# All value groups of a graph in the next turn, and x1 transposed into two banks, in a two-block graph kernel

## The chip, the cores and the metric

One Trainium2 chip, one core. The metric is the device time of one execution in microseconds (us), from the first to the last instruction with what lies around it. Three runs of the kernel before took 1785.26, 1789.31 and 1790.86 us: median 1789.31 us. TensorE (PE) multiplies into PSUM, VectorE (DVE) and ScalarE (ACT) read PSUM and SBUF, GpSimd (POOL) works on SBUF alone, SyncE (SP) issues all DMAs.

## The reference

32 graphs of 256 nodes with 384 features. Two blocks, each followed by an addition and a layer norm:

```python
for l in range(L):                                    # block 0, L = 2
    u = u_left * adj_tri + u_left * diag_mask + u_right * swapaxes(adj_tri, 1, 2)
    delta_exp_u = exp(u) * adj                        # u_left = h (h W_left^T)^T / sqrt(H), ...
    attention = delta_exp_u / (sum(delta_exp_u, axis=2) + 1e-10)
    h = relu(layer_norm(attention @ (h @ W_lin[l].T + b_lin[l]), ln_a[l], ln_b[l]))
x1 = layernorm(x + h)
q, k, v = 12 heads of x1 @ Wq + bq, x1 @ Wk + bk, x1 @ Wv + bv   # block 1
scores = q k^T / sqrt(32) + beta * adj, masked with -9e15 where adj is 0
out = layernorm(x1 + softmax(scores) @ v)
```

## The kernel before, in words

The kernel is software-pipelined over graphs: in one turn, block 0 of graph n = t + 1 ("gnn") runs beside block 1, the attention, of graph t ("gat"). Turns -1, 0, 30 and 31 are written out, turns 1 to 29 run in a loop. Each engine has its own hand-written order of steps, and semaphores counted per graph tie them together; `pe.wait_ge(sig[name], count(name, graph, k))` waits for the k-th event of that graph. Matrices of block 0 and the projections are split into a high and a low part (`_hi`, `_lo`), so that a product is three matmuls (L343 to L345).

TensorE's order in a turn: `project(0, 0)`, what is left of the last graph's heads, the other projections and bilinear forms of layer 0, the six transpositions of x1 (L480, one bank for each of three chunks), `query_key(0)`, the `context` steps of layer 0, `query_key(1)`, `query_key(2)`, values, the transposed hidden state (L469), then the twelve heads of graph t between the steps of layer 1: `head_scores` (L512), `head_transpose` (L377) two heads later. The heads share a ring of three PSUM banks (4 to 6), used in the order scores 0, scores 1, scores 2, transposed 0, scores 3, transposed 1, ...; a use waits until the one three places before it has been read. `wait_ring_free` is that wait (L370). So the transposition of head 7 waits for VectorE's maximum of head 8 (`heads(8)`, L1026).

The banks 0 to 3 are handed round in the order of the list `SHARED`; bank 7 (`PV_BANK`) takes the values. Four heads make a value group ("chunk"): `head_values(chunk)` multiplies the transposed probabilities of four heads, each with 32 columns of the array, sixteen matmuls 128x32 (L393); ScalarE copies the result (`copy_values`, L624), TensorE transposes it back (`transpose_values`, L402), VectorE divides by the sums (`read_values`, L795 and L802), GpSimd adds x1 (`add_x1`, L1203). Group 0 stands between the transposition of head 4 and the scores of head 7, group 1 behind the scores of head 11, group 2 in the next turn behind x1's transpositions. ScalarE copies the transposed heads into `probs_t` (L618), VectorE those of heads 0 and 2 (L1040); `probs_t` has five slots.

Other steps that the prediction touches: VectorE's `mask_scores` (L865, L869), `mask_exponentials` (L879, L883, L885), `context_row` (L894 to L899), `layer_scale` in `normalise_hidden` (L913, L915, then L922); ScalarE's `exponential` (L651); GpSimd's `roots` (L1226: a root for the norm), `split_x` (L1158, L1160: the next graph's x into high and low part, which `project(0, 0)` waits for) and `keep_x1` (L1211); SyncE's `stack` (L280: 36 DMAs that stack the heads' queries and keys, from VectorE's `query_key(0)` on), then the store and `load_xt` (L265).

Of the kernel before, what the change touches and what calls it, by code (L numbers as in the profile page):

```python
# [33 lines left out]
HEADS = 12  # L34
HD = D // HEADS
P = 128
# [16 lines left out]
    "x1t_filled": DC, "qkv_filled": DC + SC, "qk_filled": HEADS, "pt_filled": HEADS,  # L53
# [3 lines left out]
    "x1t_hi": DC, "qk_hi": 2 * DC, "p_done": HEADS, "pt_act": HEADS - len(PT_ON_VECTOR), "pvt_copied": DC,  # L57
# [4 lines left out]
    "masked_ready": 1, "amask_ready": 1, "x1t_lo": DC, "qk_lo": DC, "v_ready": SC, "max_done": HEADS,  # L62
    "pt_dve": len(PT_ON_VECTOR), "recip_ready": DC, "pv_read": DC, "z_ready": DC, "x1_kept": 1, "stats2_ready": 1, "var2_ready": 1, "out_ready": 1,
# [14 lines left out]
    + [("x1t", k, 1, "x1t_lo", k + 1) for k in range(DC)]  # L78
# [27 lines left out]
PT_SLOTS = 5  # L106
# [18 lines left out]
def two_block_kernel(nc, x, xt, adj, adjt, w_gnn, b_lin, ln_a, ln_b, ln_cols, w_qkv, bqk_cols, bv, beta, out):  # L125
    ctx = ExitStack()
    with ctx:
# [42 lines left out]
        pvt = sb("pvt", [P, S])  # L170
# [3 lines left out]
        last_values = sb("last_values", [P, SC, P])  # L174
# [67 lines left out]
        def ring(what, h):  # L242
            return psum[:, RING_BANK + RING_AT[what, h] % 3, :]

# [95 lines left out]
        def _(pe):  # L340
# [40 lines left out]
            def head_values(chunk, g):  # L381
# [7 lines left out]
                pe.wait_ge(sig["pv_read"], count("pv_read", g, chunk))  # L389
                for k in range(SC):  # L390
                    for quarter in range(HPC):
                        h = chunk * HPC + quarter
                        last = nc.tensor.matmul(psum[quarter * HD:quarter * HD + HD, PV_BANK, 0:S],  # L393
# [4 lines left out]
            def transpose_values(chunk, g):  # L398

                pe.wait_ge(sig["pvt_copied"], count("pvt_copied", g, chunk + 1))  # L400
                for i in range(SC):
                    last = nc.tensor.transpose(psum[:, PV_BANK, S + i * P:S + (i + 1) * P],  # L402
                                               pvt[:, i * P:(i + 1) * P], ident[:])
                last.then_inc(sig["pv_filled"], 1)

            def body(t, n, gat, gnn, more, older):
# [66 lines left out]
                def transpose_x1(k):  # L473
# [4 lines left out]
                    wait_shared_free(pe, "x1t", k, t, n, gat, gnn)  # L478
                    for s in range(SC):
                        last = nc.tensor.transpose(shared("x1t", k)[:, s * P:(s + 1) * P],  # L480
                                                   x1[:, s, k * P:(k + 1) * P], ident[:])
                    last.then_inc(sig["x1t_filled"], 1)

                def query_key(c):
# [6 lines left out]
                    for i in range(2):  # L491
                        for k in range(DC):
                            pe.wait_ge(sig["x1t_lo"], count("x1t_lo", t, k + 1))
# [813 lines left out]
```

## Time and profile before

| what | value |
|---|---|
| median of three runs | 1789.31 us |
| the profiled execution | 1789.24 us, span 1787.40 us, mean granted clock of TensorE 0.989 |
| busy in the span | PE 1740.3 us (97%), DVE 1395.1 (78%), ACT 1007.2 (56%), POOL 562.5 (31%) |
| DMA | 136.74 MB, 28.6% of the 16 engines' time |
| one steady turn | 53.63 us (25 of the 29 of turns 1 to 29), 54.2 to 54.3 us (4 of them) |

The profile is of one execution. Times in rows are microseconds from the start of the span. A turn repeats thirty times; the rows below are of the one from 433.22 to 486.85 us (from one `project(0, 0)` to the next) unless they say otherwise. Where a row groups instructions (x4, x16), the first number is the first one's start, the second the time from there to the last one's end. "SPq" is SyncE's DMA queue.

### The profile page before, as it was taken

How to read it: one execution, taken by the hardware profiler on the slowest of the kernel's cores; microseconds unless marked ns; L12 is line 12 of the kernel's file. 1: busy time of each engine (PE TensorE's matmuls, PEld its weight loads, DVE VectorE, ACT ScalarE, POOL GpSimd, SP SyncE). 2: the span in 40 equal slices, each digit the busy share in tenths (PEclk: the TensorE clock that was granted, in tenths of full speed). 3: DMA queues.
4: the chain of work that ended last, by engine and by line, in shares of the span. 5: the costliest groups of instructions: out<-in, count | busy, mean ns of one | idle time of the engine just before them, and what ended most of it. 6: DMA issues, size and time to landing. Idle time of an engine off the chain costs nothing.

```text
span 1787.4 us, 45614 instructions
## 1 busy us (share of the span) xinstructions
PE 1740.3 (97%) x13338; PEld 1637.8 (92%) x13338; DVE 1395.1 (78%) x4365; ACT 1007.2 (56%) x2860; POOL 562.5 (31%) x774
## 2 busy tenths in 40 slices
PE   7999999999999999999999999999999999999975
PEld 7999999999999999999999999999999999999964
DVE  4878778878778878778878778878778878778873
ACT  3356655556655566655566655566655566655554
POOL 2223233233233233223233323233233333233312
PEclk9999999999999999999999999999999999999987
DMA  5123332223332223232223232223232223232212
GB/s 180 42 66 89 78 83 64 71 70 88 79 82 64 70 69 91 76 85 61 70 72 91 76 85 59 71 72 91 76 81 62 71 73 91 76 81 62 71 47 71
DMA packets 132123, 136.74 MB, mean 77 GB/s; under 512 B 21632, under 2 KB 119680, under 8 KB 132096
## 3 DMA queue, kind: packets, MB, share of 16 engines
q1 hardware_dynamic: 132096, 136.41, 28.6%
q8 instruction: 14, 0.23, 0.0%
q14 instruction: 13, 0.11, 0.0%
HBM read 48.24 MB, written 12.58 MB: 34 GB/s over the span
## 4 chain that ended last, share of the span: by engine, by line
PE 92%; DVE 3%; issue 1%; SPq 1%; ACT 1%; DMA 1%; POOL 0%; DVEq 0%; POOLq 0%; ACTq 0%
PE psum L343 23%; PE psum L345 23%; PE psum L344 23%; PE psum L377 10%; PE psum L393 5%; PE psum L512 5%; PE psum L480 1%; PE psum L469 1%; SPq L280 1%; PE psum L402 1%; DVE scores_sb L1026 0%; DMA probs_sb<-w_gnn 0%; DVE e_hi_sb L883 0%; DVE w_lo_sb L823 0%; DVE u_sb L865 0%
## 5 line engine op out<-in xcount | busy, mean ns | idle before, releaser
L697 ACT ACTIVATE probs_sb<-scores_sb,neg_max_sb 128x256 f32<-128x256 f32 x768 | 382.0, 499 | 138.6 <-DVE neg_max_sb L1026 138.6
L1026 DVE CUSTOM_DVE_ANT_0 scores_sb<-psum,amask_sb 128x256 f32<-128x256 f32 x768 | 288.7, 419 | 113.2 <-PE psum L512 81.7
L343 PE MATMUL psum<-act_hi_sb,w_hi_sb 128*128 128x256 f32 x1152 | 337.0, 293 | 6.2 <-DVE w_lo_sb L823 5.6
L345 PE MATMUL psum<-act_hi_sb,w_lo_sb 128*128 128x256 f32 x1152 | 326.6, 284 | 0.0
L344 PE MATMUL psum<-act_lo_sb,w_hi_sb 128*128 128x256 f32 x1152 | 326.4, 283 | 0.0
L377 PE MATMUL psum<-ident_sb,probs_sb 128*128 128x128 f32 x1536 | 234.7, 279 | 6.8 <-DVE neg_max_sb L1026 4.3
L343 PEld LDWEIGHTS psum<-act_hi_sb,w_hi_sb 128*128 128x128 f32 x1152 | 220.4, 191 | 6.5 <-issue 6.5
L344 PEld LDWEIGHTS psum<-act_lo_sb,w_hi_sb 128*128 128x128 f32 x1152 | 220.7, 192 | 0.0
L345 PEld LDWEIGHTS psum<-act_hi_sb,w_lo_sb 128*128 128x128 f32 x1152 | 220.3, 191 | 0.0
L377 PEld LDWEIGHTS psum<-ident_sb,probs_sb 128*128 128x128 f32 x1536 | 175.5, 141 | 43.2 <-issue 15.4
L618 ACT ACTIVATE probs_t_sb<-psum 128x512 f32<-128x512 f32 x320 | 185.2, 589 | 44.5 <-PE psum L377 44.5
L686 ACT ACTIVATE qk_sb<-psum,bqk_col_sb 128x256 fp32r<-128x256 f32 x192 | 80.7, 472 | 196.2 <-PE psum L345 196.2
L1006 DVE SCALAR_TENSOR_TENSOR qk_sb<-psum,bqk_col_sb,qk_sb 128x256 fp32r<-128x256 f32 x192 | 84.1, 479 | 113.6 <-ACT qk_sb L686 106.3
L343 PE MATMUL psum<-x1t_hi_sb,w_hi_sb 128*128 128x256 f32 x576 | 166.6, 289 | 1.3 <-DVE x1t_lo_sb L997 1.3
L637 ACT ACTIVATE n_hi_sb<-psum 128x512 fp32r<-128x512 f32 x192 | 113.6, 592 | 95.9 <-PE psum L345 94.1
L345 PE MATMUL psum<-x1t_hi_sb,w_lo_sb 128*128 128x256 f32 x576 | 163.1, 283 | 0.0
L344 PE MATMUL psum<-x1t_lo_sb,w_hi_sb 128*128 128x256 f32 x576 | 163.1, 283 | 0.0
L512 PE MATMUL psum<-qk_stack_sb 96*128 96x256 f32 x768 | 156.4, 299 | 1.8 <-ACT probs_t_sb L618 1.5
L697 ACT ACTIVATION_READ_ACCUMULATOR probs_sb<-scores_sb,neg_max_sb 128x1 f32 x768 | 144.2, 188 | 0.0
L1158 POOL CAST act_hi_sb<-xt_raw_sb 128x768 fp32r<-128x768 f32 x32 | 29.2, 912 | 361.6 <-DMA xt_raw_sb<-xt 301.7
L853 DVE TENSOR_TENSOR n_lo_sb<-psum,n_hi_sb 128x512 fp32r<-128x512 f32 x192 | 128.6, 683 | 13.0 <-ACT n_hi_sb L637 9.5
L512 PEld LDWEIGHTS psum<-qk_stack_sb 96*128 96x128 f32 x768 | 120.9, 191 | 16.3 <-issue 14.8
(111 smaller groups left out, 4467.3 us busy)
## 6 DMA issues: line engine op xcount, KB each, us to landing
qk_stack_sb<-qk_sb SPq DMA_DIRECT2D x1152, 64.0 KB, 2.0
xt_raw_sb<-xt SPq DMA_DIRECT2D x32, 384.0 KB, 3.5
x_rows_sb<-x SPq DMA_DIRECT2D x32, 384.0 KB, 3.0
out<-o_sb SPq DMA_DIRECT2D x32, 384.0 KB, 2.7
adj_rows_sb<-adj SPq DMA_DIRECT2D x32, 256.0 KB, 2.7
adjt_rows_sb<-adjt SPq DMA_DIRECT2D x32, 256.0 KB, 2.6
scores_sb<-w_gnn SPq DMA_DIRECT2D x2, 576.0 KB, 6.6
probs_sb<-w_gnn SPq DMA_DIRECT2D x2, 576.0 KB, 8.1
```

The lines of the kernel that those rows point to most:

```text
L343: nc.tensor.matmul(dst, a_hi, b_hi, start=first, stop=False)
L344: nc.tensor.matmul(dst, a_hi, b_lo, start=False, stop=False)
L345: return nc.tensor.matmul(dst, a_lo, b_hi, start=False, stop=last)
L377: last = nc.tensor.transpose(ring("pt", h)[:, k * S + i * P:k * S + (i + 1) * P], probs[:, h % 3, i, k * P:(k + 1) * P], ident[:])
L393: last = nc.tensor.matmul(psum[quarter * HD:quarter * HD + HD, PV_BANK, 0:S], v[:, k, h * HD:h * HD + HD], probs_t[:, h % PT_SLOTS, k, :], ...
L512: last = nc.tensor.matmul(ring("qk", h)[:, i * S:(i + 1) * S], qk_stack[0:3 * HD, chunk % 2, slot, 0, i * P:(i + 1) * P], qk_stack[0:3 * H ...
L618: nc.scalar.activation(probs_t[:, h % PT_SLOTS, :, :].rearrange("p k s -> p (k s)"), ring("pt", h), ACT.Copy).then_inc(sig["pt_act"], 1)
L637: nc.scalar.activation(n_hi[:, f, :], bank, ACT.Copy).then_inc(sig["proj_hi"], 1)
L697: last = nc.scalar.activation(probs[:, k % 3, i, :], scores[:, k % 3, i, :], ACT.Exp, bias=neg_max[:, k, i:i + 1], scale=-1.0, accum_out=p ...
L853: nc.vector.tensor_tensor(lo, bank, hi.bitcast(F32), ALU.subtract).then_inc(sig["proj_lo"], 1)
L1006: last = nc.vector.scalar_tensor_tensor(qk[:, c, 3 * i, :], shared("qk", c)[:, i * S:(i + 1) * S], bqk_col[:, i * DC + c:i * DC + c + 1], ...
L1026: last = nc.vector.tensor_tensor_reduce(out=scores[:, h % 3, i, :], in0=ring("qk", h)[:, i * S:(i + 1) * S], in1=amask[:, i, :], scale=-1. ...
```

## The change

`head_values` and `transpose_values` of all three groups of a graph stand in the next turn, behind x1's transpositions and behind `query_key(0)`; in the last turn the old places are kept (`if not gnn`). `probs_t` has twelve slots. Groups 0 and 1 take the two halves of bank 7, group 2 a place in the round of shared banks, the one that the third bank of x1 had. ScalarE copies the three groups one after the other into rows of `scores` that are free then, VectorE reads them in one go ahead of `query_key(0)`, into `new_values`. GpSimd keeps the whole of x1 in `o` (768 columns instead of 256) and adds the values in one addition of 768 columns, behind `roots(0)`, instead of three of 256. x1 is transposed into two banks (four and two transpositions), and evacuated by two instructions per engine instead of three. The transposition of head 9 and its copy move to the start of the next turn, to those of heads 10 and 11.

```diff
-    + [("x1t", k, 1, "x1t_lo", k + 1) for k in range(DC)]
+    + [("x1t", g, 1, "x1t_lo", 1 + g) for g in range(2)]
+    + [("pv", 0, 1, "pv_read", 0)]
-PT_SLOTS = 5
+PT_SLOTS = HEADS
+        def values_at(chunk):
+            if chunk < 2:
+                return psum[:, PV_BANK, chunk * S:(chunk + 1) * S]
+            return shared("pv", 0)[:, 0:S]
+        def with_bank(chunk, g):
+            return chunk + 1 if g_is_last(g) else max(chunk + 1, 2)
...
@@ TensorE @@
                 if older:
-                    transpose_values(1, t - 1)
-                    head_transpose(HEADS - 2, t - 1)
-                if older:
-                    head_transpose(HEADS - 1, t - 1)
+                    for h in range(HEADS - 3, HEADS):
+                        head_transpose(h, t - 1)
...
                 transpose_x1(0)
                 transpose_x1(1)
-                transpose_x1(2)
                 if older:
+                    head_values(0, t - 1)
+                    head_values(1, t - 1)
+                    wait_shared_free(pe, "pv", 0, t, n, gat, gnn)
                     head_values(2, t - 1)
                 query_key(0)
                 if older:
-                    transpose_values(2, t - 1)
+                    for chunk in range(DC):
+                        transpose_values(chunk, t - 1)
...
                 transpose_head(4)
-                if gat:
+                if not gnn:
                     head_values(0, t)
...
                 transpose_head(5)
-                if gat:
+                if not gnn:
                     transpose_values(0, t)
...
                 head_scores(11)
-                if gat:
+                if not gnn:
+                    transpose_head(9)
                     head_values(1, t)
-                transpose_head(9)
...
@@ ScalarE @@
                 exponential(0, 1)
                 if older:
-                    copy_values(2, t - 1)
+                    for chunk in range(DC):
+                        copy_values(chunk, t - 1)
                 split_exponential(1)
...
@@ VectorE @@
                 def opening():
-                    if older:
-                        read_values(1, t - 1)
                     shift_rows()
...
                     first_weight(3)
+                    if older:
+                        for chunk in range(DC):
+                            sums_inverted(chunk, t - 1)
+                        for chunk in range(DC):
+                            read_values(chunk, t - 1)
                     query_key(0)
-                    if older:
-                        read_values(2, t - 1)
...
                     heads(10)
-                    if gat:
+                    if not gnn:
+                        sums_inverted(0, t)
                         read_values(0, t)
...
@@ GpSimd @@
+            def add_x1(g):
+                pool.wait_ge(sig["x1_kept"], count("x1_kept", g, 1))
+                pool.wait_ge(sig["pv_read"], count("pv_read", g, DC))
+                nc.gpsimd.tensor_tensor(o[:], o[:], new_values[:], ALU.add).then_inc(sig["z_ready"], 1)
...
-                nc.gpsimd.tensor_copy(o[:, :, cols], x1[:, :, cols]).then_inc(sig["x1_kept"], 1)
+                nc.gpsimd.tensor_copy(o[:], x1[:]).then_inc(sig["x1_kept"], 1)
...
-                if older:
-                    add_x1(t - 1, 1)
                 if gat:
                     inverse_root(mv, root, t, "var_ready", LAYERS + 1, "var_shifted", "root_ready")
                 mask_exponentials()
-                if older:
-                    add_x1(t - 1, 2)
                 roots(0)
                 if older:
+                    add_x1(t - 1)
                     last_root(t - 1)
                     normalise_out(t - 1)
                 if gnn and more:
                     split_x(n + 1)
                 if gat:
                     keep_x1(t)
-                    add_x1(t, 0)
                 roots(1)
```

The program is also built with `dynamic_dma_scratch_size=1024`, which makes room in SBUF.

## Rows read from the trace of the kernel before

**Rows 1.** Busy time by stretch: stretch, length, PE, PEld, DVE, ACT, POOL, clock, DMA.

```profile
433.22:486.85 53.63, 53.61 (x417) 50.62 (x416) 43.02 (x137) 31.07 (x89) 17.58 (x24) 1.00 0.28 76
```

**Rows 2.** Waits of TensorE: us in total, times, longest us.

```profile
PE psum L377 <- DVE neg_max_sb L1026: 4.3, 7, 1.3
```

**Rows 3.** Timeline of TensorE around `context(1, 0)`: start, length, instruction, idle before.

```profile
480.66 0.40 PE L512 MATMUL psum<-qk_stack_sb 96*128 96x256 f32 x2
480.90 0.60 PE L377 MATMUL psum<-ident_sb,probs_sb 128*128 128x128 f32 x4
...
481.58 0.34 PE L343 MATMUL psum<-lin_hi_sb,e_hi_sb 128*128 128x386 f32 x1
...
482.47 0.34 PE L345 MATMUL psum<-lin_hi_sb,e_lo_sb 128*128 128x386 f32 x1
482.78 0.66 PE L377 MATMUL psum<-ident_sb,probs_sb 128*128 128x128 f32 x4
```

**Rows 4.** Timeline of TensorE around value group 0.

```profile
474.93 0.65 PE L377 MATMUL psum<-ident_sb,probs_sb 128*128 128x128 f32 x4
475.51 1.07 PE L393 MATMUL psum<-probs_t_sb,v_sb 128*32 128x256 f32 x16
...
476.85 0.34 PE L343 MATMUL psum<-n_hi_sb,act_hi_sb 128*128 128x384 f32 x1
```

**Rows 5.** Timeline of TensorE around value group 1, to the next turn's projection.

```profile
484.58 0.60 PE L377 MATMUL psum<-ident_sb,probs_sb 128*128 128x128 f32 x4
...
487.06 0.28 PE L344 MATMUL psum<-act_lo_sb,w_hi_sb 128*128 128x256 f32 x1
```

**Rows 6.** The line of the value groups: duration ns min/median/max, first and last start.

```profile
L393 PE MATMUL psum<-probs_t_sb,v_sb x1536: 376/379/637, 100.1 to 1775.8; 128*32 128x256 f32 x192
```

**Rows 7.** Timeline of VectorE from `heads(6)` to the end of `heads(8)`.

```profile
475.16 0.42 DVE L1026 CUSTOM_DVE_ANT_0 scores_sb<-psum,amask_sb 128x256 f32<-128x256 f32 x1 [0.86 <-PE psum L512]
...
477.19 0.42 DVE L1026 CUSTOM_DVE_ANT_0 scores_sb<-psum,amask_sb 128x256 f32<-128x256 f32 x1 [0.45 <-ACT probs_sb L697]
...
477.88 0.42 DVE L879 TENSOR_TENSOR u_sb<-u_sb,adjt_rows_sb 128x256 f32<-128x256 f32 x1
...
482.64 0.08 DVE L1026 DVE_READ_ACCUMULATOR2_ANT neg_max_sb<- 128x1 f32 x1
```

**Rows 8.** Timeline of ScalarE: the exponential of layer 1, row block 0.

```profile
476.98 0.40 ACT L651 ACTIVATE u_sb<-u_sb 128x256 f32<-128x256 f32 x1
```

**Rows 9.** Timelines of VectorE and GpSimd in one of the longer turns.

```profile
588.40 1.06 DVE L885 TENSOR_TENSOR e_lo_sb<-u_sb,e_hi_sb 128x256 fp32r<-128x256 f32 x1
...
588.37 0.83 POOL L1158 CAST act_hi_sb<-xt_raw_sb 128x768 fp32r<-128x768 f32 x1 [10.73 <-PE psum L345]
```

**Rows 10.** Timelines of GpSimd, VectorE and TensorE around `transpose_hidden`, and `split_x`.

```profile
456.64 0.71 POOL L1226 TENSOR_TENSOR root_sb<-mv_sb,half_sb 128x2 f32<-128x2 f32 x1 [1.98 <-DVE mv_sb L908]
...
482.35 1.83 POOL L1160 TENSOR_TENSOR act_lo_sb<-xt_raw_sb,act_hi_sb 128x768 fp32r<-128x768 f32 x1
...
457.48 0.15 DVE L913 SCALAR_TENSOR_TENSOR scale_sb<-root_sb,eps_sum_sb 128x2 f32<-128x2 f32 x1
...
457.87 0.87 DVE L922 TENSOR_SCALAR c_sb<-c_sb,mv_sb,scale_sb 128x384 f32<-128x384 f32 x2
...
459.34 0.82 PE L469 MATMUL psum<-ident_sb,c_sb 128*128 128x128 f32 x6
```

**Rows 11.** Timelines of GpSimd and VectorE in the first turn (block 0 alone).

```profile
54.42 1.90 POOL L1160 TENSOR_TENSOR act_lo_sb<-xt_raw_sb,act_hi_sb 128x768 fp32r<-128x768 f32 x1
...
54.65 1.82 DVE L883 CAST e_hi_sb<-u_sb 128x256 fp32r<-128x256 f32 x1
56.50 0.43 DVE L885 TENSOR_TENSOR e_lo_sb<-u_sb,e_hi_sb 128x256 fp32r<-128x256 f32 x1
```

**Rows 12.** Timeline of SyncE's queue: the load of the next graph's x.

```profile
477.58 0.40 SPq L265 DMA_DIRECT2D xt_raw_sb<-xt  x1
```

**Rows 13.** The chain that ended last, in the last turn.

```profile
1735.69 1.87 PE psum L393 x16
```

More of the change, by code:

```diff
@@ L243, in ring, with g_is_last, values_copy @@
             return psum[:, RING_BANK + RING_AT[what, h] % 3, :]
+        def values_at(chunk):
+            if chunk < 2:
+                return psum[:, PV_BANK, chunk * S:(chunk + 1) * S]
+            return shared("pv", 0)[:, 0:S]
+        def g_is_last(g):
+            return isinstance(g, int) and g == B - 1
+        def with_bank(chunk, g):
+            return chunk + 1 if g_is_last(g) else max(chunk + 1, 2)
+        def values_copy(chunk, g):
+            if g_is_last(g):
+                return xt_raw[:, chunk, :]
+            return scores[:, chunk, 0, :]
         def transposed(bank, g):
@@ L392, in head_values @@
                         h = chunk * HPC + quarter
-                        last = nc.tensor.matmul(psum[quarter * HD:quarter * HD + HD, PV_BANK, 0:S],
+                        last = nc.tensor.matmul(values_at(chunk)[quarter * HD:quarter * HD + HD, :],
                                                 v[:, k, h * HD:h * HD + HD],
@@ L477, in transpose_x1 @@
                     pe.wait_ge(sig["x1_ready"], count("x1_ready", t, 1))
[L478 to L481, printed above, removed]
+                    wait_shared_free(pe, "x1t", g, t, n, gat, gnn)
+                    bank, chunks = transposed(shared("x1t", g), g)
+                    for i, k in enumerate(range(chunks.start, chunks.stop)):
+                        for s in range(SC):
+                            last = nc.tensor.transpose(bank[:, i, s * P:(s + 1) * P],
+                                                       x1[:, s, k * P:(k + 1) * P], ident[:])
                     last.then_inc(sig["x1t_filled"], 1)
@@ L702, in body @@
                 if older:
-                    copy_transposed(HEADS - 2, t - 1)
-                if older:
-                    copy_transposed(HEADS - 1, t - 1)
+                    for h in range(HEADS - 3, HEADS):
+                        copy_transposed(h, t - 1)
                 def copy_head(h):
@@ L767, in body @@
                 heads(10)
+                if not gnn:
+                    copy_head(9)
                 heads(11)
-                if gat:
+                if not gnn:
                     copy_values(1, t)
-                copy_head(9)
             for m in range(3):
@@ L1139, in _ @@
             rest()
-            read_values(1, B - 1)
-            read_values(2, B - 1)
+            for chunk in (1, 2):
+                sums_inverted(chunk, B - 1)
+                read_values(chunk, B - 1)
             out_stats(B - 1)
@@ L1264, in _ @@
             bodies(pool, body)
-            add_x1(B - 1, 1)
-            add_x1(B - 1, 2)
+            add_x1(B - 1)
             last_root(B - 1)
```

79 lines of the change are left out of this document (34 added, 45 removed).

## The prediction, before the changed kernel was run

> **What bounds the kernel now.** I read first the busy time by stage for one steady turn: TensorE is busy 53.61 us of a turn of 53.63 us, VectorE 43.02, ScalarE 31.07, GpSimd 17.58 [rows 1]. So TensorE sets the time. Then the list of what TensorE waited for: the largest entry that recurs is the transposition of a head (L377) waiting for `neg_max` of VectorE, and it comes to 4.3 us, in 7 places [rows 2]. That list is too kind. A record of a matmul is longer than its place in the stream (0.34 us each, where five steps take 482.47 - 481.58, so 0.18 a step) [rows 3], so a wait under some 0.15 us does not show; I therefore worked with start-to-start times in the timeline of TensorE, and asked at each moved piece which engine would be late next.
>
> **Part 1, the switches of the array (TensorE).** Four transpositions and the two matmuls of a head's scores take 0.68 us with nothing between them (480.90 to 481.58), of which the scores are 0.24 (480.66 to 480.90), so four transpositions are 0.44 [rows 3]. With the values of group 0 between them the same pieces take 476.85 - 474.93 = 1.92 us [rows 4]: that group costs 1.24, of which 0.05 is a wait of the transposition, so 1.2. Around group 1, from the transposition of head 8 to the second matmul of the next turn's projection, it is 487.06 - 484.58 = 2.48 us [rows 5], against 0.68 + 0.44 + 0.12 (one matmul, half of the scores' 0.24) = 1.24 without it: group 1 costs 1.24. A group's sixteen matmuls are four steps of four: from the first start to the last there are (1.07 - 0.38) = 0.69 us, three steps, so 0.22 to 0.23 each [rows 4, 6], 0.89 for a group that follows another one. Put behind one another, groups 0 and 1 cost 2 x 0.89 = 1.78 instead of 2.44: **-0.66 us** a turn. If nothing were saved between groups the bound is 2 x 1.0 and -0.44; I take -0.66, since the row itself shows the inner steps. The Trainium skill, "TensorEngine Tiling (Array Packing)", Key Properties, has this as a rule: a change of the tiling mode drains TensorE. By that rule alone the sum would be the -0.66; it is the first rival below.
>
> The six transpositions of the values move as they are (0.22 a pair), the transposition of head 9 moves over the turn's edge, x1's six transpositions fill two banks instead of three: no TensorE time. The evacuation of x1 becomes 2 + 2 instructions instead of 3 + 3, under 2.7 us of values instead of 1.0: hidden, and it was hidden before. ScalarE's three copies of values and VectorE's three reads move to a stretch where TensorE does values, queries and transpositions; the copies end under `query_key(0)`, the reads under the two `context` steps. The wait of `query_key(1)` for the third read has about 1 us to spare.
>
> **Part 2, the wait of `transpose_head(7)`.** It needs the ring bank of head 8's scores, so it waits for VectorE's `heads(8)`. Now TensorE arrives with 0.14 us of waiting (482.47 to 482.78, where the step is 0.18; 0.31 - 0.18 is 0.13 to 0.14) [rows 3], just when VectorE's last reading of head 8's maximum, at 482.64, ends [rows 7]. VectorE's order from `heads(6)` at 475.16 to there is not touched by the change. What it can win in this stretch is one idle time: it stood idle for 0.45 us ahead of `heads(7)` at 477.19, because the scores of head 7 came late, behind group 0. Now `heads(7)` can follow `mask_scores` at once, but the next step, L879 at 477.88, needs ScalarE's exponential, which ends at 476.98 + 0.40 = 477.38 and itself follows the exponentials of head 6 that are not moved [rows 7, 8]. So VectorE gains 477.88 - 477.42 = 0.46 us and no more. TensorE loses 1.2 + 0.22 (group 0 and its pair of transpositions) = 1.42 us of work before this point. Its wait grows from 0.14 to 0.14 + 1.42 - 0.46 = 1.10: **+0.96 us** a turn, which eats the -0.66. That this place is tight the trace shows by itself: in 4 of turns 1 to 29 L885, a link of the same VectorE stretch, takes 1.06 us instead of 0.43 (the first of the four in rows 9, an ordinary one in rows 11), and each of these turns is 0.6 us longer. Behind this point nothing gets later on its own: VectorE loses two reads (about 0.6 each) before x1 is ready, TensorE loses 1.24 + 0.22.
>
> **Part 3, `add_x1` behind `roots(0)` (GpSimd).** Before, GpSimd had nothing to do after `roots(0)` (456.64 + 0.71). Now it adds 768 columns right there; the other GpSimd operation of that form, L1160, takes 1.83 us [rows 10]. VectorE's next step, L913, reads two tiles in SBUF (root and eps_sum) and came at 457.48. The rows show what happens when VectorE meets a GpSimd operation that has begun: a cast of 256 columns took 1.82 us, until L1160, begun 0.23 us earlier, was over, and the operation of the same width behind it 0.43 [rows 11]; the same in the long L885 of rows 9, begun 0.03 us behind GpSimd's cast. The Trainium skill, "SBUF — State Buffer", section Who interferes with whom, says so as a rule: VectorE with two SBUF inputs and a GpSimd instruction that reads SBUF exclude one another for a whole instruction, and the first to issue wins. The rule speaks against this place for the addition, and the trace agrees by the two pairs of rows just named.
>
> VectorE reaches its context rows some 0.6 us earlier than before, measured against TensorE: `query_key(0)` ends at about the same time (the three reads ahead of it run while it would have waited for ScalarE), and no read follows it. So `roots(0)` runs from about 456.05 to 456.75 and the addition to about 458.55. L913 ends near 458.65 instead of 457.63: 1.0 us late. `transpose_hidden` at 459.34 [rows 10] has 0.5 us of slack (the two L922 end at 457.87 + 0.87), so TensorE waits 0.5 to **0.6 us** more. If the roots come as late as before, it is 1.2; if VectorE is not held up, 0. I take 0.6.
>
> A third meeting of the two is open: GpSimd's cast of the next x (L1158) came behind the start of L885 in 25 turns and ahead of it in 4 [rows 9]. Parts 2 and 3 shift VectorE by -0.46 and +0.6 against the loading of x, so they stay within 0.2 us of each other. If GpSimd wins in all turns that is 0.64 more in each; I take it as often as before (4 in 29), thus nothing.
>
> **SyncE and GpSimd ahead of `project(0, 0)`.** SyncE starts its 36 stacking DMAs when VectorE has finished `query_key(0)`; behind them come the store and the load of x, at 477.58 [rows 12], and GpSimd's L1160 ends at 482.35 + 1.83 = 484.18 [rows 10]. The three reads now stand ahead of VectorE's `query_key(0)`, but TensorE's `query_key(1)` stands later by as much: the chain keeps its place against the work behind it. TensorE would reach `project(0, 0)` at 486.85 (the turn's end in rows 1) - 0.46 - 1.24 - 0.44 = 484.7 (and 0.6 later by part 3). GpSimd's `keep_x1`, three times as wide, follows the split and has 3 us until `roots(1)`: hidden. So 0.5 us or more of slack is left, of 486.85 - 484.18 = 2.7 before: hidden, but it would be the next bound.
>
> **Sum.** -0.66 + 0.96 + 0.6 = +0.9 us a turn; 29 turns that have both the old and the new place: +26.1. Ends: graph 0's turn loses group 0 and 1 without getting any at its start, -0.46 - 1.24 - 0.22 = -1.9. The turn to the last graph ends with VectorE, not TensorE: +1.78 + 0.44 - 0.46 - 1.2 (two reads) + 0.6 = +1.2. In the last graph two groups more stand ahead of its first queries; one takes 1.87 us there [rows 13], so +1.8 to +3.7, I take +2.3, and 0.5 for the reads ahead of `query_key(0)`; its last addition is 768 columns wide instead of 256, 1.83 us [rows 10] instead of about a third of that and a start, +1.1. Together +3. The profiled execution took 1789.24 us (span 1787.40; the median of the three runs is 1789.31): 1789.2 + 26 + 3 = **1818**.
>
> **Rivals.**
> - *The switches decide* (ends on the other side, not slower): VectorE keeps up at `transpose_head(7)` after all, so parts 2 and 3 cost nothing. Then TensorE reaches `project(0, 0)` at 483.6, ahead of the split of x at 484.18, and waits 0.5 there: -0.66 - 0.14 + 0.54 = -0.26 a turn, 1789 - 7.5 + 2.5 = **1784**. If x came sooner too, -0.8: 1769. For it speaks only that TensorE is busy in 53.61 of 53.63 us; against it, that VectorE's stretch is in program order and its operations keep their length. It decides once VectorE would be 1 us faster in that stretch. 0.07.
> - *GpSimd's addition hides*: part 3 costs nothing, +0.3 a turn: 1789 + 8.7 + 2.5, less up to 2.5 us if the four long L885 vanish: **1798 to 1800**. For it: L913 has only 2 elements a row. 0.15.
> - *GpSimd wins the race at L885 in every turn*, or the addition ends later: +0.64 or +0.6 a turn: **1835 to 1853**. For it: the shift of +0.6 brings L883, L885 and the cast together. 0.18.
> - Something that I hold for late is not, and the gains and losses cancel: **1784 to 1795**. 0.05.
>
> **How the numbers follow.** Forecast 0.55. A measurement of this kernel can tell 0.3% (5.4 us) from no change. Faster by more is half of the first rival and a little of the last: 0.05. Within 0.3%: the other half, most of the last and some of the second: 0.10. Slower 0.85. The range leaves out the first rival, part of the last, and the top of the third: 1796 to 1842.
>
> **What would show it.** Right: TensorE's head transposition 7 starts about 1 us behind the last matmul of `context(1, 0)` in every turn, with VectorE's `neg_max` named; L913 lasts or starts about 1 us late behind a GpSimd addition of 1.83 us, and the transposition of the hidden state waits for VectorE's `c`; the three groups stand as 48 matmuls in some 2.75 us; a turn is 54.5 us. Wrong: a turn under 53.6 us; or no wait at `transpose_head(7)`, then VectorE's chain was mis-sized; or a wait at `project(0, 0)` for the split of x.

## The result, and the profile after

The changed kernel took 1820.41 us (median of 4 runs, 1815.89 to 1822.32) against 1788.75 us of the kernel before on the same chip: ratio 1.0175, 95% interval 1.0149 to 1.0201. The forecast was 1818 us. The profiled execution has a span of 1820.0 us, 32.6 us more than before.

Two turns of the changed kernel, one ordinary and one long, and the value groups of the last graph, by stretch (columns as in [rows 1]):

```profile
452.25:506.64 54.39, 53.13 (x416) 50.61 (x414) 43.51 (x135) 30.64 (x88) 17.30 (x22) 1.00 0.29 75
342.30:397.40 55.10, 53.18 (x416) 50.67 (x415) 44.16 (x135) 30.64 (x88) 17.20 (x22) 1.00 0.28 74
...
1762.90:1768.00 5.10, 5.10 (x50) 2.24 (x49) 1.27 (x5) 1.19 (x4) 0.00 (x0) 0.54 0.02 3
```

TensorE was busy in all but 0.02 us of a turn before; now 1.26 us of the 54.39 are idle. Counted from one transposition of x1 to the next, turns 1 to 29 sum to 1584.9 us against 1557.7: 16 of them take 54.4 us, 13 take 54.9 to 55.1. What TensorE waited for (us in total, times, longest; [rows 2] had 4.3, 7 and 1.3 in place of the first):

```profile
PE psum L397 <- DVE neg_max_sb L1053: 42.3, 33, 1.7
...
PE psum L489 <- DVE c_sb L949: 6.9, 31, 0.4
```

TensorE's timeline in three places of the ordinary turn: around the transposition of the hidden state (L489), around that of head 7 (L397), and at the value groups (L413):

```profile
466.46 0.34 PE L365 MATMUL psum<-w_hi_sb,x1t_lo_sb 128*128 128x384 f32 x1
467.01 0.87 PE L489 MATMUL psum<-ident_sb,c_sb 128*128 128x128 f32 x6 [0.22 <-DVE c_sb L949]
...
488.76 0.34 PE L365 MATMUL psum<-lin_hi_sb,e_lo_sb 128*128 128x386 f32 x1
490.14 0.66 PE L397 MATMUL psum<-ident_sb,probs_sb 128*128 128x128 f32 x4 [1.04 <-DVE neg_max_sb L1053]
...
506.64 0.82 PE L502 MATMUL psum<-ident_sb,x_sb 128*128 128x128 f32 x6
507.38 2.80 PE L413 MATMUL psum<-probs_t_sb,v_sb 128*32 128x256 f32 x48
510.11 0.39 PE L363 MATMUL psum<-x1t_hi_sb,w_hi_sb 128*128 128x256 f32 x1
```

The transposition of head 7 starts 1.38 us behind the last matmul of `context(1, 0)`, where the step between those is 0.18: a wait of 1.20 ([rows 3]: 0.13 to 0.14). The 48 matmuls of the values take 510.11 - 507.38 = 2.73 us in one row ([rows 4] and [rows 5] had groups of 1.2). The transposed hidden state starts 0.55 us behind the matmul ahead of it instead of 0.17.

GpSimd and VectorE in the same ordinary turn, at the norm of the hidden state and at the second mask, and then in a long turn, at the second mask:

```profile
463.33 0.70 POOL L1250 TENSOR_TENSOR root_sb<-mv_sb,half_sb 128x2 f32<-128x2 f32 x1 [5.95 <-DVE mv_sb L935]
463.99 1.85 POOL L1228 TENSOR_TENSOR o_sb<-o_sb,new_values_sb 128x768 f32<-128x768 f32 x1
...
463.98 0.88 DVE L1033 SCALAR_TENSOR_TENSOR qk_sb<-psum,bqk_col_sb,qk_sb 128x256 fp32r<-128x256 f32 x2 [0.73 <-ACT qk_sb L711]
464.77 1.08 DVE L940 SCALAR_TENSOR_TENSOR scale_sb<-root_sb,eps_sum_sb 128x2 f32<-128x2 f32 x1
...
488.51 0.42 DVE L912 TENSOR_TENSOR e_lo_sb<-u_sb,e_hi_sb 128x256 fp32r<-128x256 f32 x1
...
488.62 1.00 POOL L1187 CAST act_hi_sb<-xt_raw_sb 128x768 fp32r<-128x768 f32 x1 [10.51 <-DMA xt_raw_sb<-xt]
...
433.31 0.97 POOL L1187 CAST act_hi_sb<-xt_raw_sb 128x768 fp32r<-128x768 f32 x1 [10.10 <-DMA xt_raw_sb<-xt]
...
433.63 0.92 DVE L912 TENSOR_TENSOR e_lo_sb<-u_sb,e_hi_sb 128x256 fp32r<-128x256 f32 x1
```

L940 (L913 of before, 0.15 us in [rows 10]) takes 1.08 us and ends with the addition (464.77 + 1.08 = 465.85; 463.99 + 1.85 = 465.84). The two L1033 just ahead of it, which read PSUM and one tile of SBUF besides a column of biases, take 0.88 us together under the same addition, as they do in the run below without it (459.84, 0.88 us). L912 (L885 of before) comes 0.11 us ahead of GpSimd's cast in the ordinary turn and takes 0.42; in the long turn it comes 0.32 us behind it and takes 0.92. Over turns 1 to 29 the cast starts 0.01 us behind L912 at the median, where it was 0.16 us behind L885 before; L912 is the later one, and long, in exactly the 13 long turns.

### The profile page after: what moved, and what is told of

It reads as the page before. It is cut to its first block, busy times and chain, and to the rows that moved or that the text cites. A ratio compares the mean times of both kernels' runs of the same rounds, so it can differ in the third digit from the quotient of the medians.

```text
span 1820.0 us, 45420 instructions
## 1 busy us (share of the span) xinstructions
PE 1728.5 (95%) x13338; PEld 1639.8 (90%) x13338; DVE 1413.7 (78%) x4333; ACT 993.4 (55%) x2828; POOL 553.0 (30%) x710
## 4 chain that ended last, share of the span: by engine, by line
PE 75%; DVE 14%; issue 6%; ACT 2%; DVEq 1%; POOL 0%; DMA 0%; POOLq 0%; SPq 0%; ACTq 0%
PE psum L363 19%; PE psum L365 18%; PE psum L364 18%; PE psum L397 7%; PE psum L413 5%; PE psum L534 4%; DVE scores_sb L1053 2%; DVE u_sb L892 2%; DVE scale_sb L940 2%; DVE u_sb L906 2%; PE psum L489 2%; PE psum L502 1%; DVE e_hi_sb L910 1%; PE psum L422 1%; DVE c_sb L949 1%
## 5 line engine op out<-in xcount | busy, mean ns | idle before, releaser
L397 PE MATMUL psum<-ident_sb,probs_sb 128*128 128x128 f32 x1536 | 227.6, 277 | 46.9 <-DVE neg_max_sb L1053 42.3
L397 PEld LDWEIGHTS psum<-ident_sb,probs_sb 128*128 128x128 f32 x1536 | 175.4, 141 | 66.3 <-DVE neg_max_sb L1053 47.2
L642 ACT ACTIVATE probs_t_sb<-psum 128x512 f32<-128x512 f32 x320 | 181.2, 588 | 18.9 <-PE psum L397 18.9
L1250 POOL TENSOR_TENSOR root_sb<-mv_sb,half_sb 128x2 f32<-128x2 f32 x64 | 49.6, 775 | 308.3 <-DVE mv_sb L935 308.3
L363 PE MATMUL psum<-w_hi_sb,act_hi_sb 128*128 128x384 f32 x384 | 134.1, 349 | 0.0
```

The costliest lines, as they stand in the source:

```text
L363: nc.tensor.matmul(dst, a_hi, b_hi, start=first, stop=False)
L397: last = nc.tensor.transpose(ring("pt", h)[:, k * S + i * P:k * S + (i + 1) * P], probs[:, h % 3, i, k * P:(k + 1) * P], ident[:])
L642: nc.scalar.activation(probs_t[:, h % PT_SLOTS, :, :].rearrange("p k s -> p (k s)"), ring("pt", h), ACT.Copy).then_inc(sig["pt_act"], 1)
```

## The experiments

Each ratio is to the kernel before on the same chip, with its 95% interval. Turns are counted as above; the changed kernel's mean turn is 54.65 us (before: 53.71).

**The addition ahead of the roots.** GpSimd is idle there.

```diff
                 mask_exponentials()
-                roots(0)
                 if older:
                     add_x1(t - 1)
+                roots(0)
```

> The changed kernel with one swap on GpSimd: the 768-wide add_x1(t-1) stands ahead of roots(0) instead of behind it. Its data are read by 459.70 in the steady turn that begins at 452.25, GpSimd is idle from 457.37 to 463.33, so it should run from about 459.75 to 461.6 and be over before the roots. Theory (the addition holds up VectorE's layer_scale, L940, which took 1.08 us instead of 0.16 and ended 0.02 us behind the addition): L940 takes 0.16 us again, the transposition of the hidden state follows without its 0.4 to 0.6 us, and the turn falls from 54.39 to about 53.8 us. VectorE and TensorE then come 0.6 us earlier against the load of the next x, so the e_lo subtraction of the second mask (L912), which met GpSimd's cast 0.11 us apart, is always ahead of it and the twelve turns of 55.0 us go too: 1820 - 29 x 0.85 = 1796 us. Rival (the place of the addition is without effect, the roots themselves or the late context rows hold up L940): 1820 us, and L940 still late.

1797.15 us, ratio 1.0065 (1.0049 to 1.0080); all 29 turns 53.93 to 53.97. GpSimd's timeline, and the line of `layer_scale` (duration ns min/median/max):

```profile
455.64 1.86 POOL L1228 TENSOR_TENSOR o_sb<-o_sb,new_values_sb 128x768 f32<-128x768 f32 x1 [2.41 <-DVE new_values_sb L829]
459.18 0.70 POOL L1250 TENSOR_TENSOR root_sb<-mv_sb,half_sb 128x2 f32<-128x2 f32 x1 [1.69 <-DVE mv_sb L935]
```

```profile
L940 DVE SCALAR_TENSOR_TENSOR scale_sb<-root_sb,eps_sum_sb x64: 149/152/161, 35.9 to 1732.5; 128x2 f32<-128x2 f32 x64
```

L940 is never longer than 0.16 us, and no turn is a long one. An ordinary turn gained 54.39 - 53.95 = 0.44 us, not 0.6. Between TensorE's starts, the two transpositions of the hidden state with the matmuls ahead of them had grown by 0.59 us. Of this 0.16 came back behind `project(1, 0)`: in the kernel before, the transposition of head 0 stands there 0.28 us behind the last matmul where the step is 0.12, as it waits for ScalarE's exponential of head 0, and in the changed kernel it does not wait.

**Three narrow additions in the same place.** GpSimd is as long busy, its single instruction shorter.

```diff
-                nc.gpsimd.tensor_tensor(o[:], o[:], new_values[:], ALU.add).then_inc(sig["z_ready"], 1)
+                for chunk in range(DC):
+                    cols = slice(chunk * P, chunk * P + P)
+                    last = nc.gpsimd.tensor_tensor(o[:, :, cols], o[:, :, cols], new_values[:, :, cols], ALU.add)
+                last.then_inc(sig["z_ready"], 1)
```

> The changed kernel with add_x1 at its place behind roots(0), but as three additions of 256 columns instead of one of 768: GpSimd is as long busy there, only a single instruction is shorter. In the steady turn of the changed kernel the addition ran from 463.98 to 465.83 and L940 was issued at 464.77. Theory (VectorE waits for the GpSimd instruction in progress, not for GpSimd's work as a whole): the second of the three is in progress when L940 comes, L940 runs when that is over, some 0.4 to 0.5 us earlier than now, the transposition of the hidden state waits some 0.1 us, L912 comes ahead of the cast: turn 53.9 to 54.1 us, about 1802 us. Rival (VectorE is kept out until all of GpSimd's additions are over): L940 ends as late as now or later, 1820 us or more.

1807.79 us, ratio 1.0079 (1.0064 to 1.0095); ordinary turn 54.17, and four turns of 54.8 in which L912 meets the cast and takes 1.0 to 1.06 us. GpSimd and VectorE:

```profile
460.48 2.13 POOL L1230 TENSOR_TENSOR o_sb<-o_sb,new_values_sb 128x256 f32<-128x256 f32 x3
...
461.27 0.66 DVE L940 SCALAR_TENSOR_TENSOR scale_sb<-root_sb,eps_sum_sb 128x2 f32<-128x2 f32 x1
```

L940 is free after 0.66 us, when the second of three additions of 0.7 each is over, and while GpSimd goes on to 462.61. So the instruction in progress holds VectorE up, not GpSimd's work as a whole.

**One addition more in the kernel before.** The reverse: the suspected cost alone, in the old kernel. The addition goes into a buffer that nobody reads.

```diff
+        spare = sb("spare", [P, SC, D])
                 roots(0)
                 if older:
+                    pool.wait_ge(sig["spare_done"], count("spare_done", t - 1, 0))
+                    nc.gpsimd.tensor_tensor(spare[:], b_lin_bc[:], b_lin_bc[:], ALU.add)\
+                        .then_inc(sig["spare_done"], 1)
                     last_root(t - 1)
```

> The kernel before, with nothing of the change but one GpSimd addition of 768 columns more, right behind roots(0), from a constant into a spare buffer that nobody reads (the spare buffer's room comes from the smaller DMA scratch that the changed kernel also has). No engine waits for its result. Theory: in the steady turn the roots end at 457.35 and L913 was issued at 457.48, so it is held up until about 459.2, c is ready near 460.3 and the transposition of the hidden state, at 459.34 before, waits 0.9 to 1.0 us; VectorE is then 1 us later against the load of x, so that L883 or L885 meets the cast, and the subtraction behind it, in most turns: 0.6 to 2 us more, turn 55.2 to 56.8: 1835 to 1875 us, I take 1845. Rival (an addition that nobody waits for costs nothing, as GpSimd is idle in 2 of 3 parts of the turn): 1786 us, and L913 takes 0.15 us.

1822.59 us, ratio 1.0156 (1.0141 to 1.0172): an instruction whose result nobody needs costs as much as nearly the whole change. All turns 54.8 to 54.9. GpSimd and VectorE, at the norm and at the second mask:

```profile
464.80 1.47 POOL L1253 TENSOR_TENSOR spare_sb<-b_lin_bc_sb 128x768 f32<-128x768 f32 x1
...
464.97 1.31 DVE L914 SCALAR_TENSOR_TENSOR scale_sb<-root_sb,eps_sum_sb 128x2 f32<-128x2 f32 x1
...
489.19 0.82 POOL L1159 CAST act_hi_sb<-xt_raw_sb 128x768 fp32r<-128x768 f32 x1 [10.66 <-PE psum L346]
...
489.31 0.99 DVE L886 TENSOR_TENSOR e_lo_sb<-u_sb,e_hi_sb 128x256 fp32r<-128x256 f32 x1
```

By TensorE's starts the first meeting costs 0.66 us a turn, and the second, which now happens in every turn, 0.57 more. In all 29 turns the load of x is there first, and the cast starts when TensorE's last projection of layer 1 (L346) is over, 0.10 to 0.14 us ahead of L886. Less than expected: this addition, with one tile as both operands, took 1.47 us and not 1.83, and L886 met the cast alone.

**The cast waits for the second mask.** The third meeting by itself, in the changed kernel.

```diff
                 pool.wait_ge(sig["xt_loaded"], count("xt_loaded", g, 16))
+                pool.wait_ge(sig["e_lo1"], count("e_lo1", g, 0))
```

> The changed kernel with one wait more on GpSimd: split_x also waits until VectorE has written e_lo of the second mask (L912), so that the cast of the next x never starts ahead of L912. Theory (the twelve of 29 turns that take 55.0 instead of 54.4 us are those in which the cast starts ahead of L912 and holds it up, by about 0.6 us): no turn is long any more, L912 takes 0.43 us everywhere, all turns 54.4 us; the cast starts 0.4 us later in the other turns, and the split of x still has some 0.7 us of its slack of 1.08 us: 1820 - 12 x 0.6 = 1813 us. Rival (the long turns come from the load of x itself or from elsewhere): long turns stay, 1820 us or, by the added wait, more.

1813.84 us, ratio 1.0150 (1.0136 to 1.0164). All 29 turns are 54.39 or 54.40 us; the long ones that are gone were 13, not 12. One of them by stretch:

```profile
453.02:507.42 54.40, 53.14 (x415) 50.64 (x414) 43.50 (x135) 30.62 (x88) 17.07 (x22) 1.00 0.29 75
```

So the long turns were the meeting of L912 with the cast: with the order tied, none is left.

**Head 8 ahead of the second mask (VectorE).**

```diff
                     mask_scores(1, 1)
+                    heads(8)
                     mask_exponentials(1)
                     project(1, 4)
-                    heads(8)
```

> The changed kernel with one move on VectorE: heads(8) stands right behind mask_scores(1, 1), ahead of mask_exponentials(1). VectorE was idle there for 0.48 us, and the scores of head 8 are there at 487.20, just as mask_scores ends at 487.24. Theory (the transposition of head 7 waits 1.2 us for heads(8) only because of VectorE's order): that wait goes in every turn, heads(8) ends near 487.95. What is late next is then either the second mask, 0.2 to 0.7 us later, whose L912 at 488.7 falls just behind the start of GpSimd's cast at 488.62 and is held up to 489.7 in nearly every turn, so that context(1, 1) waits some 0.9 us: turn about 54.1, 1805 us; or, if L912 is not held up, the split of the next x at 491.54, which project(0, 0) would reach at 491.42: turn 53.3, 1781 us. I take 1803. Rival (the bank is not what the transposition of head 7 waits for): its wait of 1.2 us stays and the time is 1820 or more.

1859.22 us, ratio 1.0401 (1.0369 to 1.0432): the wait of head 7 is gone and the kernel is 2.2% slower than the changed one. Turns of 54.1 us (6), 55.7 (10) and 57.2 (13). A turn of 57.2 us, GpSimd, VectorE and TensorE, and below it three turns and two stretches behind the wait (columns as in [rows 1]; the clock is the third number from the right):

```profile
323.78 0.82 POOL L1187 CAST act_hi_sb<-xt_raw_sb 128x768 fp32r<-128x768 f32 x1 [10.48 <-DMA xt_raw_sb<-xt]
324.69 1.80 POOL L1189 TENSOR_TENSOR act_lo_sb<-xt_raw_sb,act_hi_sb 128x768 fp32r<-128x768 f32 x1
...
323.90 0.85 DVE L910 CAST e_hi_sb<-u_sb 128x256 fp32r<-128x256 f32 x1
324.79 1.99 DVE L912 TENSOR_TENSOR e_lo_sb<-u_sb,e_hi_sb 128x256 fp32r<-128x256 f32 x1
...
327.30 0.44 PE L363 MATMUL psum<-lin_hi_sb,e_hi_sb 128*128 128x386 f32 x1 [2.31 <-DVE lin_lo_sb L880]
```

```profile
287.46:344.69 57.23, 54.71 (x416) 52.28 (x415) 45.74 (x135) 30.83 (x88) 17.29 (x22) 0.97 0.27 71
231.72:287.46 55.74, 53.19 (x415) 50.79 (x414) 45.57 (x135) 30.83 (x88) 17.35 (x22) 1.00 0.28 73
177.64:231.72 54.08, 53.18 (x415) 50.75 (x414) 43.92 (x135) 30.83 (x88) 17.26 (x22) 1.00 0.28 75
...
328.50:329.50 1.00, 1.00 (x7) 1.00 (x6) 0.97 (x5) 0.72 (x4) 0.00 (x0) 0.59 0.54 187
329.50:330.50 1.00, 1.00 (x7) 1.00 (x6) 0.91 (x4) 1.00 (x4) 0.00 (x0) 0.50 0.00 0
```

With head 8 first, VectorE's L910 comes 0.12 us behind the cast and waits for it; that puts L912 0.10 us behind GpSimd's subtraction, and it waits for that too. VectorE is 2.1 us late in 23 turns (L910 0.85 instead of 0.29, L912 1.99 instead of 0.42), and `context(1, 1)` waits 2.31 us for `lin_lo` in the turn shown. In 13 of these 23, the longest turns, TensorE's granted clock falls to its lower level, 1.2 GHz (0.50 in the last line), soon after it has resumed work: another 1.5 us. In the other 10 it stays at 1.00. The expectation had the place of the meeting, but one lost meeting instead of two.

The Trainium skill, "SBUF — State Buffer", Who interferes with whom, names casts, too, among the VectorE operations that can keep both engines' shared port pair; L910, a cast with one input, held up from 0.29 to 0.85 us, agrees.

**Both moves.** The two diffs above together.

> The changed kernel with both moves: add_x1(t-1) ahead of roots(0) on GpSimd, and heads(8) ahead of mask_exponentials(1) on VectorE. Theory: neither L940 nor the transposition of head 7 waits; VectorE's second mask stands 0.6 us earlier than with the second move alone, so L912 (about 488.1) is over before GpSimd's cast (488.6). TensorE would reach project(0, 0) 1.8 us earlier than in the changed kernel (492.62), the split of x is ready at 491.54, so that the gain ends there: 1.08 us a turn, turn 53.3 us with a wait of 0.7 us at project(0, 0) for act_lo: 1820 - 29 x (54.64 - 53.3) = 1782 us, where 54.64 is the mean turn of the changed kernel. If the load of x comes sooner too: down to 1765. Rival (the two waits hide one another, so that only one of the two gains is had): 1796.

1791.67 us, ratio 1.0029 (1.0017 to 1.0041); turns 53.65 to 53.82, one of 54.39. TensorE at `context(1, 1)` and at `project(0, 0)`:

```profile
483.17 0.48 PE L534 MATMUL psum<-qk_stack_sb 96*128 96x256 f32 x2
483.83 0.44 PE L363 MATMUL psum<-lin_hi_sb,e_hi_sb 128*128 128x386 f32 x1 [0.18 <-DVE lin_lo_sb L880]
...
485.35 0.48 PE L534 MATMUL psum<-qk_stack_sb 96*128 96x256 f32 x2
486.16 0.38 PE L363 MATMUL psum<-act_hi_sb,w_hi_sb 128*128 128x256 f32 x1 [0.33 <-POOL act_lo_sb L1189]
```

A head's scores take 0.31 us where nothing waits (490.56 to 490.87 in the changed kernel), here 0.66 and 0.81: TensorE waits 0.35 us for the second mask, which head 8 makes later, and 0.50 us for the split of x, the next bound that the prediction had named. Against the expectation L912 still meets the cast, in 17 turns (0.93 to 1.09 us instead of 0.42): `context(1, 1)` then waits some 0.9 to 1.0 us, and `project(0, 0)` no longer at all, so these turns are as long as the others. The turn gained 0.66 us over an ordinary one, not the 1.08 expected.

**TensorE's order made to fit.** The addition ahead of the roots, and:

```diff
                 context(1, 0)
+                context(1, 1)
                 transpose_head(7)
                 head_scores(10)
-                context(1, 1)
```

with head 11 transposed and copied behind `project(0, 1)`.

> The changed kernel with the addition ahead of the roots, VectorE's order left as it is, and TensorE's order made to fit it: context(1, 1) stands ahead of transpose_head(7), which waits for VectorE's heads(8) anyway; and head 11, whose probabilities would else come too late, is transposed and copied one projection later. Theory, in the turn of the kernel with the addition ahead of the roots that begins at 448.11: context(1, 1) follows context(1, 0) at about 484.9 (its lin_lo ends at 484.84, a wait of 0.5) in place of the wait of 1.2 us of the transposition of head 7, which then needs no wait; TensorE reaches project(0, 0) near 487.3 instead of 488.04, just when the split of x ends (487.2 to 487.4): -0.7 us a turn, turn 53.3, 1797 - 29 x 0.67 = 1778 us, under both kernels. Rival (what is won is given back at the split of x, at the transposition of head 8 or at the next turn's heads): 1790 to 1797 us.

1800.11 us, ratio 1.0036 (1.0023 to 1.0048); turns of 54.0 us: by the turns nothing is won over the addition ahead of the roots alone (53.95), where 53.3 was expected. By the ratios it is 0.3%, but the two ran on different chips (the kernel before took 1793.70 us on this one, 1786.27 on the other), so a gain of that size is not shown. TensorE:

```profile
485.57 0.44 PE L363 MATMUL psum<-lin_hi_sb,e_hi_sb 128*128 128x386 f32 x1 [0.37 <-DVE lin_lo_sb L884]
...
487.45 0.65 PE L397 MATMUL psum<-ident_sb,probs_sb 128*128 128x128 f32 x4
488.02 0.51 PE L534 MATMUL psum<-qk_stack_sb 96*128 96x256 f32 x2
488.68 0.38 PE L363 MATMUL psum<-act_hi_sb,w_hi_sb 128*128 128x256 f32 x1
```

The wait of head 7 is gone, and comes back in pieces: 0.4 us at `context(1, 1)` for the second mask, 0.2 us at the scores of head 11 (488.02), whose bank ScalarE's copy of head 7 empties at 487.97, behind its exponential of head 8; and 0.35 us at `project(0, 0)`, 0.66 behind those scores instead of 0.31, for which the list of waits names no engine. ScalarE's copy, and the branch at the end of the loop on TensorE's sequencer (duration ns, start):

```profile
487.37 0.60 ACT L644 ACTIVATE probs_t_sb<-psum 128x512 f32<-128x512 f32 x1
```

```profile
L273 PEldq COMPARE_BRANCH  x1: 208/208/208, 488.1 to 488.1; - x1
```

`project(0, 0)` starts 39.9 us into the turn, as without the move. The first two pieces hang on VectorE's order, as the wait of head 7 does. The third is the end of the loop: the sequencer comes to the branch only when the waiting scores of head 11 have started, and `project(0, 0)` follows the branch after 0.56 us. Without the move these scores do not wait, the sequencer is ahead of them (branch 0.65 us ahead of `project(0, 0)`), and nothing of it shows. The last of the 29 turns, behind which the loop ends, agrees: `project(0, 0)` is 0.34 us behind the scores there, and the turn takes 53.64 us.

**One group apart.** What a change of the array's shape costs.

```diff
                 transpose_x1(0)
+                if older:
+                    head_values(0, t - 1)
                 transpose_x1(1)
                 if older:
-                    head_values(0, t - 1)
                     head_values(1, t - 1)
```

> The changed kernel with value group 0 taken out of the row of three and set between the two halves of x1's transposition, so that TensorE changes from transpositions to values and back once more; work and number of instructions are the same, and the second half of x1 is not needed until 0.7 us into query_key(0). Theory (a group that stands alone costs 1.2 us, one that follows another 0.89): the two groups behind one another still take about 1.85, the one apart 1.2: +0.3 us a turn, turn 54.7 us, 1820 + 9 = 1829 us. Rival (the change of shape is free, groups cost the same anywhere): 1820 us.

1838.43 us (1834.67 to 1847.14, and the profile is of the longest), ratio 1.0242 (1.0226 to 1.0257). TensorE in a turn of 54.69 us:

```profile
455.27 0.60 PE L502 MATMUL psum<-ident_sb,x_sb 128*128 128x128 f32 x4
455.80 1.07 PE L413 MATMUL psum<-probs_t_sb,v_sb 128*32 128x256 f32 x16
456.80 0.44 PE L502 MATMUL psum<-ident_sb,x_sb 128*128 128x128 f32 x2
457.17 1.93 PE L413 MATMUL psum<-probs_t_sb,v_sb 128*32 128x256 f32 x32
459.03 0.39 PE L363 MATMUL psum<-x1t_hi_sb,w_hi_sb 128*128 128x256 f32 x1
```

From the first to the last of these rows it is 3.76 us, against 510.11 - 506.64 = 3.47 in the changed kernel: +0.29 for the same work, and the turn is 54.69 against 54.39. Only 4 turns are so: 0.3 us is enough to put the subtraction of the second mask (L913 in this run) behind the cast in 22 others (55.2 to 55.4). In the 3 that take 58 to 60 us VectorE loses twice in a row, as in the run with head 8 first (L911 0.95 us, L913 1.99), and the granted clock falls to its lower level. So most of the time lost in this run is again the meeting and not the switch.

**All late steps moved.** Besides both moves: the scores of head 8 ahead of `project(1, 4)` on TensorE, the load of x ahead of the store, head 11 one projection later, and the cast of x on ScalarE:

```diff
                 copy_head(6)
+                if gnn and more:
+                    act.wait_ge(sig["xt_loaded"], count("xt_loaded", n + 1, 16))
+                    ...
+                    nc.scalar.activation(act_hi[:], xt_raw[:], ACT.Copy).then_inc(sig["xt_hi"], 1)
                 heads(8)
```

> The changed kernel with the steps that the runs so far showed to be late next all moved: the addition ahead of the roots; on VectorE heads(8) ahead of the second mask, and on TensorE its scores ahead of project(1, 4), so that VectorE need not wait for them; the cast of the next x on ScalarE, ahead of heads(8) there, so that GpSimd has only the subtraction and begins it behind VectorE's second mask; the load of x ahead of the store; head 11 transposed and copied one projection later. Theory: no step of VectorE's masks meets a GpSimd instruction, context(1, 1) waits no more than 0.1 us, TensorE reaches project(0, 0) 38.7 us into the turn (39.93 in the kernel with the addition ahead of the roots alone) with the split of x ready at the same time: turn 53.1 us against 53.7 of the kernel before, which is -0.6 x 29 = -17 us, of which the later tail gives back some 5: 0.993 of the kernel before. Rival (ScalarE's chain behind heads(8), with the cast in it, is late for the heads 9 to 11, or the subtraction comes ahead of L912): turn 53.7 or more, 1.000 to 1.005 of the kernel before.

1774.00 us, ratio **0.9893** (0.9876 to 0.9911), where 0.993 was expected: faster than both kernels. Its turn by stretch, and TensorE at the scores of head 8 (L535):

```profile
443.13:496.27 53.14, 53.03 (x416) 50.77 (x415) 42.73 (x135) 31.45 (x89) 16.43 (x21) 1.00 0.29 77
```

```profile
475.40 0.60 PE L398 MATMUL psum<-ident_sb,probs_sb 128*128 128x128 f32 x4
476.09 0.51 PE L535 MATMUL psum<-qk_stack_sb 96*128 96x256 f32 x2
```

TensorE is idle in 0.11 us of the turn. ScalarE's cast starts 0.01 to 0.06 us ahead of VectorE's subtraction (L922) in 28 of the 29 turns, and L922 never takes more than 0.43 us: a cast on ScalarE does not hold it up. Some 0.33 us are left where the early scores follow the four transpositions after 0.69 us instead of 0.36.

**The same moves without the change.** The kernel before with heads(8), its scores, the cast and the load of x moved in the same way.

> The kernel before with the moves of the last run that can be made without the change: heads(8) ahead of the second mask, its scores ahead of project(1, 4), the cast of the next x on ScalarE, the load of x ahead of the store. The value groups stay apart and in their old places. Theory (the groups behind one another save TensorE 0.66 us a turn, and the moves only close the waits that the change opens): TensorE has only 0.14 us of waiting at the transposition of head 7 to win and the four turns that are 0.6 longer, and loses up to 0.3 us where the early scores of head 8 wait for their bank: turn 53.5 to 53.8 us, 0.998 to 1.003 of the kernel before. Rival (the last run's gain came from the moves, not from the groups): turn 53.2 us or less, 0.99 of the kernel before.

1778.99 us, ratio 0.9954 (0.9940 to 0.9967); turn by stretch:

```profile
444.72:498.10 53.38, 53.35 (x416) 50.58 (x414) 43.05 (x136) 31.60 (x91) 16.51 (x23) 1.00 0.30 76
```

By the mean turns, 53.71 before, 53.40 here and 53.18 in the last run, the moves alone are worth 0.31 us in the old kernel (a little more than the expected 0.998), and the change another 0.22, or 0.55 with the 0.33 above. That is most of the 0.66 of part 1. The two runs differ in the whole of the change and not in the groups alone, so that it is the groups is argued here and not shown.

## Why the prediction was right or wrong

Between TensorE's starts, piece by piece (the two turns' timelines set against one another), an ordinary turn of the changed kernel is 0.76 us longer than one of before; with the long turns the mean is +0.94 (predicted +0.9). The sum of the parts came out through errors that cancel, so that the total is this close is in part luck:

| step | predicted | measured |
|---|---|---|
| part 1, groups and switches (+2.16 at the new place, -1.43 and -1.48 at the old ones) | -0.66 | -0.75 |
| part 2, `transpose_head(7)` behind VectorE's `heads(8)` | +0.96 | +1.06 |
| part 3, `add_x1` holds up `layer_scale` | +0.6 | +0.59, of which 0.16 come back at the transposition of head 0: +0.44 |
| meeting of the mask and the cast | 0 | +0.18 (13 long turns against 4) |
| ends (first and last turn, tail) | +3 us in all | +5.4 us |

- **Part 1** holds. The row of 48 gives 2.73 us (2.75 forecast), and one group set apart costs 0.29 more (1.2 - 0.89 forecast). By the Trainium skill's rule alone ("TensorEngine Tiling (Array Packing)", Key Properties) the change would have been a gain; the rule agrees with the 0.29, and in the last two runs most of the gain is there once the waits are removed.
- **Part 2** holds in mechanism: VectorE's order keeps head 7 waiting, and the wait goes when `heads(8)` is moved. The term was 0.1 us short (1.20 against a forecast wait of 1.10). TensorE's reordering shows how tight the stretch is: the wait could be moved, not removed, on TensorE's side alone.
- **Part 3** holds in place and mechanism: L940 is about 1 us late behind an addition of 1.85 us, and goes free with it; the narrow additions show that it is the single instruction, and the old kernel with one addition more that this alone, with the meeting that it brings on, costs 1.6%. The rival *the addition hides* (0.15) falls. The term was mis-sized by the 0.16 us that the transposition of head 0 had waited for ScalarE before.
- **The third meeting** is the step that failed. It was counted "as often as before (4 in 29), thus nothing", and came in 13 turns of 29, some 0.6 us each: 5.2 us more than before. The rival that it comes in every turn was wrong as well. The prediction's own shift of VectorE, -0.46 + 0.6 = +0.14 us, was right: the cast's start behind the subtraction fell from 0.16 us at the median to 0.01. What failed was to take a shift of that size for nothing: in the kernel before, the subtraction was ahead by no more than 0.09 to 0.37 us in the 25 turns that it won, and by less than 0.14 in 6 of them.
- **The ends** were mis-sized. In the last graph the three groups take 5.03 us of TensorE against 1.87 for one, +3.2 where 2.3 was taken (1.8 to 3.7 the ends), as the clock stays at its lower level for nearly all of them, 0.54 of full speed on average (the third stretch of the first fence above); and the tail from the last transposition of x1 to the end is 5.4 us longer (3.9 forecast). The first turn won 1.2 instead of 1.9, the last lost 0.7 instead of 1.2, and the first transposition of x1 comes 0.6 later, which was not in the sum. The chain that ended last has the three groups as:

```profile
1762.95 5.03 PE psum L413 x48
```

- **SyncE and the split of x** stayed hidden, and were the next bound in the run with both moves, as forecast.

## What to carry to other kernels

A step taken off the bounding engine is worth what the next engine lets it be worth: list, for each piece moved, who is late there, and follow that engine's result to the engine behind it too. An addition on an idle GpSimd is not free where VectorE reads SBUF at the same time: put GpSimd's long instructions under VectorE's reads of PSUM (the two L1033 above lost nothing), or cut them into shorter ones (L940 free after 0.66 us instead of 1.08). Two instructions of these engines that come within some tenths of a microsecond of one another are a race that any other edit can tip (lost in 4, 13 and 25 of 29 turns here), so tie their order with a semaphore or move one to a third engine before judging the edit.

## What was not expected

The losses chain: in the run with head 8 first, one lost meeting put the next VectorE instruction behind GpSimd's next, 2.1 us in all, and in 13 of those turns TensorE's granted clock fell to 1.2 GHz shortly after a wait of 2.3 us, for another 1.5 us. A move that removed a wait of 1.2 us thus cost 2.2%. And a small instruction is held up like a wide one: L940, with two elements a row, took 1.08 us instead of 0.15, to the end of GpSimd's addition.
